# Head mixing in a queue of its own, further behind each group's norm; the last group's two norms on VectorE

## The chip, the cores and the metric

The kernel runs on one core of a Trainium2 chip. The metric is the device time of one execution in microseconds, the median of several runs. The engines are named as the profile names them: PE (TensorE), DVE (VectorE), ACT (ScalarE), POOL (GpSimd), SP (SyncE, which issues the DMAs).

## The reference, cut to what matters

The whole kernel computes eight layers on x (4096 x 128), each one added to x after a layer norm. Seven of them are not touched. The fourth one, `_L1_ffn_ref`, is attention in 4 heads of width 32, where every head has 4 query sets ("experts") over one key and value, causal over 4096 positions, and is followed by a mixing over heads:

```python
scores = einsum('bnesd,bntd->bnest', q, k) * d ** 0.5 + causal
qkv = einsum('bnest,bntd->bnesd', softmax(scores), v)          # zero where sx == 0
gs = softmax(out @ gate_w + gate_b)                            # 4 gates per head and row
mixed = einsum('bnsed,bnse->bnsd', out, gs)
hn = layernorm(mixed + resid, ln_g, ln_b)                      # over 32: "Z" below
fx = hn of the four heads side by side                         # 128 wide
hx = relu(fx @ fc1_w.T + fc1_b); hx = hx @ fc2_w.T + fc2_b     # per head of 32; zero where fx == 0
hx = layernorm(hx + fx, fnorm_g, fnorm_b)                      # over 32: "Y" below
fg = softmax(fout @ fgate_w.T)                                 # over the heads
x += fout * fg
```

## The kernel before, in words

The rows are 32 tiles of 128, in 8 groups of 4 tiles (512 rows). `heads_stage` does this layer. It goes through 4 heads times 8 groups = 32 steps (`STEPS`); step st is head st // 8, group st % 8. A step has 4 units (its query sets), taken two at a time as "w", so there are 64 w.

`Schedule` writes the order of the work by hand, as one list of events. Each engine walks through the same list and issues its own part of every event, so the list sets the order on every engine's queue, and each engine works strictly in its order. The events are:

- X, Q, V: projections of a step, split into high and low parts (POOL does the subtractions, L1924 and L1931). They are put in two steps ahead, one event per key tile from the start of a step.
- M: scores of one block of 128 rows by up to 512 keys on PE (L1727, L1730), whose row maxima DVE takes (L2060). M events run up to 84 ahead of the score events (`FULL_LEAD`), four per two key tiles in the steady state. After a unit's last M, POOL makes three half-precision parts of its maxima (L1937 to L1944, semaphore `m3_ready`), and event T, 14 M events later (`TURN_LAG`), turns them on PE (L1738). A w's score events need its T.
- E: transposed scores of one key tile for both units of w (L1753) and their exponentials on ACT (L1869). A: values times exponentials on PE (L1769). w has 4 (g + 1) key tiles in group g, so between 4 and 32.
- O: after the last A of w, ACT copies the sums (L1876), PE turns them back (L1778), DVE divides.
- G, H: gates of the step: transposes (L1786), copy, product with gate_w (L1795), softmax up to its exponential.
- Z (6 pieces, `Z_PIECES`), on POOL (L1951 to L1992): weighs and sums the query sets, adds the residual, norms over 32, writes fx, and raises `z_done`.
- For the last head alone, once per group g, the head mixing: P (PE turns fx, L1803, after `z_done`), R (fc1, L1809), K (DVE), S (fc2 on PE, L1816, then three instructions on DVE, up to L2107 with `hx_ready`), Y (5 pieces on POOL, L1998 to L2021, `y_done`), U (PE turns the normed group, L1824, after `y_done`), W (product with fgate_w, L1832), F (softmax and the addition to x).

`_close` puts two A events into the list (so one close per two key tiles) and then takes entries from the queue `late`: two if `late` holds more than 5 entries, otherwise one. `None` is an entry without work, a place holder. `_turn_back`, called one close after the end of w, adds O, and for the second w of a step appends to `late`: None, G, None, H, six Z, and in the last head None, P, None, R, None, K, None, S, None, five Y, U, None, W, None, F. Mixing of a group and the gates and norm of the next step thus share one queue, first in, first out. What is left after the last A is issued at the end with nothing beside it.

The events T O G H X Q V P R S U W all use one PSUM bank in turn (`SIDE`); each waits on PE until the one before it has been read. DVE waits for `z_done` at V (step st needs Z of step st - 4) and at O (step st needs Z of step st - 2).

Of the kernel before, what the change touches and what calls it, by code (L numbers as in the profile page):

```python
# [24 lines left out]
def over(ap, n):  # L25

    return ap.unsqueeze(2).broadcast_to([ap.shape[0], ap.shape[1], n])


def rows(ap, n):  # L30

    return ap.unsqueeze(1).broadcast_to([ap.shape[0], n, ap.shape[1]])
# [1429 lines left out]
HEADS, QS, HD = 4, 4, 32  # L1462
ROOT = float(HD) ** 0.5
STACK = 3 * HD
EPS_HEAD = 1e-8
# [6 lines left out]
STEPS = HEADS * G  # L1472
QBUFS, XBUFS = 3, 4
RING, SIDE, OUT = (4, 5, 6), 3, 7
SCORE_BANKS = 3
Z_PIECES, Y_PIECES = 6, 5


# [81 lines left out]
class Schedule:  # L1560


    def __init__(self):
        self.units = [(n, sg, e) for n in range(HEADS) for sg in range(G) for e in range(QS)]
        blocks = [("M", u, r, c) for u, (n, sg, e) in enumerate(self.units) for r in range(GT) for c in range(sg + 1)]
        ends = {}
        for i, x in enumerate(blocks):
            ends[x[1]] = i + 1
        ev, waiting, k, m, turned, projected = [], [], 0, 0, 0, 0
        self.late, self.owed = [], None  # L1570

        def projection(st):
            return [("X", st)] + [("Q", st, e) for e in range(QS + 1)] + [("V", st)]

        def maxima(upto):

            nonlocal m, turned
            while m < min(upto, len(blocks)) and blocks[m][1] // QS < projected:
                ev.append(blocks[m])
                m += 1  # L1580
                if turned < len(self.units) and m >= min(ends[turned] + TURN_LAG, len(blocks)):
                    ev.append(("T", turned))
                    turned += 1

        for st in range(2):
            ev.extend(projection(st))
        projected = 2
        coming = []
        maxima(FIRST_LEAD)
        for w in range(len(self.units) // 2):  # L1590
            n, sg, e = self.units[2 * w]
            if e == 0 and w // 2 + 2 < STEPS:
                coming += [projection(w // 2 + 2)[0], None, None, None] + projection(w // 2 + 2)[1:]
            for j in range(GT * (sg + 1)):
                if j == 0:
                    maxima(ends[2 * w + 1])
                    while turned <= 2 * w + 1:
                        ev.append(("T", turned))
                        turned += 1
                ev.append(("E", w, j, k))  # L1600
                waiting.append(("A", w, j, k))
                k += 1
                goal = 2 * k + min(FULL_LEAD, FIRST_LEAD + k)
                maxima(goal - 1)
                if coming:
                    piece = coming.pop(0)
                    if piece is not None:
                        ev.append(piece)
                        projected += piece[0] == "V"
                if len(waiting) > DELAY + 1:  # L1610
                    self._close(ev, waiting.pop(0), waiting.pop(0))
                maxima(goal)
        while waiting:
            self._close(ev, waiting.pop(0), waiting.pop(0))
        if self.owed is not None:
            self._turn_back(ev)
        ev += [x for x in self.late if x is not None]
        self.events = ev

        self.maxima = [x for x in ev if x[0] == "M"]  # L1620
        self.side = [x for x in ev if x[0] in "TOGHXQVPRSUW"]
        self.users = [x for x in ev if x[0] in "MTOGHXQVPRSUW"]
        self.turn = {x: i for xs in (self.maxima, self.side) for i, x in enumerate(xs)}
        self.rank = {}
        seen = dict.fromkeys("MTOGHXQVPRSUW", 0)
        for x in self.users:
            seen[x[0]] += 1
            self.rank[x] = seen[x[0]]

        self.dve_events = list(ev)  # L1630
        for i in range(len(self.dve_events) - 2, -1, -1):
            here, behind = self.dve_events[i:i + 2]
            if here[0] in "OVSW" and behind[0] == "M":
                self.dve_events[i:i + 2] = [behind, here]

    def _turn_back(self, ev):
        ev.append(("O", self.owed))
        if self.owed % 2:
            st = self.owed // 2
            self.late += [None, ("G", st), None, ("H", st)] + [("Z", st, i) for i in range(Z_PIECES)]  # L1640
            if self.units[self.owed * 2][0] == HEADS - 1:
                g = self.units[self.owed * 2][1]
                self.late += [None, ("P", g), None, ("R", g), None, ("K", g), None, ("S", g), None]
                self.late += [("Y", g, i) for i in range(Y_PIECES)]
                self.late += [("U", g), None, ("W", g), None, ("F", g)]
        self.owed = None

    def _close(self, ev, a, b):

        ev += [a, b]  # L1650
        _, w, j, _k = b
        for _ in range(1 + (len(self.late) > 5)):
            x = self.late.pop(0) if self.late else None
            if x is not None:
                ev.append(x)
        if self.owed is not None:
            self._turn_back(ev)
        if j == GT * (self.units[2 * w][1] + 1) - 1:
            self.owed = w


def heads_stage(core, h):

    nc = core.nc
# [2 lines left out]
         ("weights", "sx_sums", "sx_high", "sx_split", "qk_sums", "qk_high", "qk_split", "v_sums", "v_in", "m_full", "m_read",  # L1667
          "nm_ready", "m3_ready", "mt_full", "mt_read", "s_full", "exped", "pv_done", "oT_full", "oT_in",
          "po_full", "po_read", "at_ready", "at_turned", "at_copied", "gate_sums", "gate_read", "shifted", "gs_exp",
          "z_done", "fx_turned", "fxT_in", "h1_sums", "h1_in", "h1_ready", "h2_sums", "h2_read", "hx_ready", "y_done",  # L1670
          "hx_turned", "hxT_in", "fg_sums", "fg_read", "fg_shifted", "fg_exp")}
    ring_bank = lambda x: core.psum[RING[sch.turn[x] % len(RING)] if x[0] == "M" else SIDE]
    released = {"M": s["m_read"], "T": s["mt_read"], "O": s["po_read"], "G": s["at_copied"], "H": s["gate_read"],
# [2 lines left out]
    group = lambda g: slice(g * GT, (g + 1) * GT)  # L1676
    by_head = lambda ap: ap.rearrange("p t (n d) -> p (t n) d", d=HD)
    head = lambda st: st // G
# [3 lines left out]
    with nc.Block() as block:  # L1682
# [227 lines left out]
        def _(pool):  # L1910
# [8 lines left out]
            for x in sch.events:  # L1919
# [13 lines left out]
                elif x[0] == "M" and x[2] == GT - 1 and x[3] == sch.units[x[1]][1]:  # L1933
# [8 lines left out]
                    pool.drain()  # L1942
                    nc.gpsimd.tensor_tensor(m3[:, :, 2], h.nd[:, :], m3[:, :, 1], ALU.subtract)
                    pool.drain().then_inc(s["m3_ready"], 1)  # L1944
                elif x[0] == "Z":
                    _, st, piece = x
                    g, mixed, sums, hn = h.gs[:, st % 2, :, :], h.mixed[:, :, :, :], h.sums[:, :, :], h.hn[:, :, :]
                    scale = h.scale[:, :]
# [36 lines left out]
                    else:  # L1985
# [4 lines left out]
                        nc.gpsimd.tensor_tensor(h.fx[:, tiles(st), head(st) * HD:(head(st) + 1) * HD], hn,  # L1990
                                                rows(h.lnb[:, :], GT), ALU.add)
                        pool.drain().then_inc(s["z_done"], 1)  # L1992
                elif x[0] == "Y":
                    _, g, piece = x
                    hx, ysum, scale = by_head(core.xn[:, group(g), :]), h.ysum[:, :, :], h.yscale[:, :]
                    if piece == 0:
                        pool.wait_ge(s["hx_ready"], g + 1)
                        nc.gpsimd.tensor_tensor(ysum[:, :, 0:HD // 2], hx[:, :, 0:HD // 2], hx[:, :, HD // 2:HD], ALU.add)  # L1998
                        pool.drain()
                        fold(ysum, HD // 2)  # L2000
                        nc.gpsimd.tensor_scalar(scale, ysum[:, :, 0], 1.0 / HD, 0.0, ALU.mult, ALU.add)
                        pool.drain()
                    elif piece == 1:
                        nc.gpsimd.tensor_tensor(hx, hx, over(scale, HD), ALU.subtract)
                        pool.drain()
                        nc.gpsimd.tensor_tensor(ysum, hx, hx, ALU.mult)
                        pool.drain()
                    elif piece == 2:
                        fold(ysum, HD)
                        nc.gpsimd.tensor_scalar(scale, ysum[:, :, 0], 1.0 / HD, EPS_HEAD, ALU.mult, ALU.add)  # L2010
                        pool.drain()
                    elif piece == 3:
                        nc.gpsimd.tensor_tensor(scale, scale, h.halfs[:, :], ALU.pow)
                        pool.drain()
                        nc.gpsimd.tensor_tensor(hx, hx, over(scale, HD), ALU.mult)
                        pool.drain()
                    else:
                        nc.gpsimd.tensor_tensor(hx, hx, rows(h.ng[:, :], GT * HEADS), ALU.mult)
                        pool.drain()
                        nc.gpsimd.tensor_tensor(hx, hx, rows(h.nb[:, :], GT * HEADS), ALU.add)  # L2020
                        pool.drain().then_inc(s["y_done"], 1)  # L2021

        @block.vector
        def _(dve):
# [19 lines left out]
            for x in sch.dve_events:  # L2044
# [38 lines left out]
                elif x[0] == "H":  # L2083
# [6 lines left out]
                    nc.vector.tensor_reduce(h.stat[:, :], g, AX.X, ALU.max)  # L2090
                    dve.drain()
                    nc.vector.tensor_tensor(g, g, over(h.stat[:, :], QS), ALU.subtract).then_inc(s["shifted"], 1)
                elif x[0] == "K":
                    g = x[1]
                    dve.wait_ge(s["h1_in"], g + 1)
# [129 lines left out]
```

## Time and profile before

| | us |
|---|---|
| median of 3 runs | 5324.31 (5321.32 to 5331.34) |
| the profiled execution | 5320.63 |
| its span | 5318.9 |
| busy PE / DVE / ACT / POOL | 4528.3 / 3393.2 / 2905.2 / 1149.5 |

The span runs from the first to the last instruction recorded; the profiled execution's own time is 1.7 us longer. All times in rows are microseconds from the start of the span. The attention layer's last head lies at about 3190 to 3944 us.

### The profile page before, as it was taken

The page shows a single profiled execution, that of the slowest core. Times are in us where ns is not written, and L with a number is a line of the kernel's source. Part 1 is how long each engine was busy: PE and PEld are TensorE (multiplying, and loading weights), DVE is VectorE, ACT ScalarE, POOL GpSimd, SP SyncE. Part 2 cuts the span into 40 slices and gives each one's busy share as a digit, 9 for nine tenths or more (in the row PEclk, how much of TensorE's full clock was granted, in tenths as well). Part 3 has the DMA queues.
Part 4 walks back from the last instruction along what each step waited for, and adds up shares of the span by engine and source line. Part 5 has one row for each costly group of instructions (what it writes and reads, how often), then busy time and mean ns, then how long its engine had stood idle before and what let it go on. Part 6 is the DMA issues. An engine that isn't in the chain of part 4 may idle for free. (4 is left out here: it accounts for less than half of the span.)

```text
span 5318.9 us, 81992 instructions
## 1 busy us (share of the span) xinstructions
PE 4528.3 (85%) x29008; PEld 2599.3 (49%) x29008; DVE 3393.2 (64%) x5356; ACT 2905.2 (55%) x4561; POOL 1149.5 (22%) x1980
## 2 busy tenths in 40 slices
PE   7778878858999989999999998888949886785998
PEld 3666668843333333333333333333318884574665
DVE  8875578846666366664566645555439995787554
ACT  6644467745556646655555554444536564464555
POOL 6100000013311232121422214432110000002555
PEclk9989989979999989999899988999969998897999
DMA  2750134400000000000000000000014430292000
GB/s 88 268 194 0 64 111 152 153 30 1 1 1 1 1 1 1 1 1 1 1 1 1 1 1 1 1 1 1 1 64 172 160 110 12 104 335 98 0 0 16
DMA packets 33686, 285.76 MB, mean 54 GB/s; under 512 B 5989, under 2 KB 14069, under 8 KB 16810
## 3 DMA queue, kind: packets, MB, share of 16 engines
q1 hardware_dynamic: 33450, 282.82, 14.5%
q8 instruction: 123, 2.02, 0.2%
q14 instruction: 113, 0.93, 0.1%
HBM read 280.71 MB, written 2.10 MB: 53 GB/s over the span
## 5 line engine op out<-in xcount | busy, mean ns | idle before, releaser
L2060 DVE TENSOR_REDUCE l1f_pm<-banks 128x1 f32<-128x512 f32 (+3 forms) x2304 | 1365.9, 641 | 760.7 <-PE banks L1727 483.6
L1869 ACT ACTIVATE l1f_PT<-banks 128x512 f32<-128x512 f32 (+3 forms) x2304 | 1135.1, 564 | 860.7 <-PE banks L1753 650.5
L1769 PE MATMUL banks<-l1f_PT,l1f_V 128*64 128x512 f32 (+3 forms) x4608 | 1059.1, 581 | 0.0
L1727 PE MATMUL banks<-l1f_kT,l1f_qT 96*128 96x512 f16 (+3 forms) x2304 | 813.7, 389 | 30.1 <-DVE l1f_pm L2060 27.4
L1753 PE MATMUL banks<-l1f_qT,l1f_kT 99*128 99x512 f16 (+3 forms) x2304 | 701.6, 371 | 22.3 <-ACT l1f_PT L1869 19.3
L1769 PEld LDWEIGHTS banks<-l1f_PT,l1f_V 128*64 128x64 f32 x4608 | 285.1, 138 | 503.3 <-issue 251.6
L1727 PEld LDWEIGHTS banks<-l1f_kT,l1f_qT 96*128 96x128 f16 x2304 | 229.3, 101 | 504.9 <-DVE l1f_pm L2060 290.7
L1753 PEld LDWEIGHTS banks<-l1f_qT,l1f_kT 99*128 99x128 f16 x2304 | 217.5, 99 | 312.2 <-ACT l1f_PT L1869 178.4
L1342 PE MATMUL banks<-l1g_R,l1a_PT 128*128 128x129 f32 x2048 | 260.7, 281 | 32.4 <-ACT l1a_PT L1273 22.9
L1342 PE MATMUL banks<-l2g_R,l2a_PT 128*128 128x129 f32 x2048 | 258.1, 279 | 30.9 <-ACT l2a_PT L1273 26.6
L1342 PEld LDWEIGHTS banks<-l1g_R,l1a_PT 128*128 128x128 f32 x2048 | 243.6, 195 | 47.0 <-ACT l1a_PT L1273 30.1
L1342 PEld LDWEIGHTS banks<-l2g_R,l2a_PT 128*128 128x128 f32 x2048 | 241.4, 193 | 44.1 <-ACT l2a_PT L1273 37.7
L607 POOL TENSOR_TENSOR l3e_halves<-l3e_hid,l3e_halves 128x512 f16<-128x512 f32 (+1 forms) x192 | 221.4, 1155 | 179.4 <-ACT l3e_halves L556 161.8
L1937 POOL TENSOR_TENSOR l1f_m<-l1f_nm,l1f_zero 128x4 f16<-128x4 f32 x128 | 27.4, 214 | 951.9 <-DVEq L2065 948.9
L620 DVE SCALAR_TENSOR_TENSOR l3e_hid<-banks,l3e_sil 128x512 f32<-128x512 f32 (+1 forms) x192 | 132.5, 690 | 124.1 <-ACT l3e_sil L595 124.1
L872 PE MATMUL banks<-l0a_Rs,l0a_high 128*128 128x258 f16 x1024 | 177.6, 275 | 38.8 <-DVE l0a_low L896 38.8
L872 PE MATMUL banks<-l3a_Rs,l3a_high 128*128 128x256 f16 x1024 | 175.6, 275 | 37.2 <-DVE l3a_low L896 37.2
L595 ACT ACTIVATE l3e_sil<-banks 128x512 f32<-128x512 f32 (+1 forms) x192 | 114.3, 595 | 169.4 <-PE banks L286 169.4
L1273 ACT ACTIVATE l1a_PT<-banks 128x1024 f32<-128x1024 f32 x128 | 127.6, 1020 | 132.6 <-PE banks L1327 132.6
L1931 POOL TENSOR_TENSOR l1f_qT<-l1f_rest,l1f_qT 32x512 f16<-32x512 f32 x128 | 147.0, 1149 | 219.0 <-ACT l1f_rest L1854 213.5
L224 PE MATMUL banks<-ident,x_normed 128*128 128x128 f32 x256 | 47.1, 370 | 167.6 <-DVE x_normed L193 167.6
L1273 ACT ACTIVATE l2a_PT<-banks 128x1024 f32<-128x1024 f32 x128 | 128.6, 1019 | 111.1 <-PE banks L1327 104.0
(423 smaller groups left out, 7973.7 us busy)
## 6 DMA issues: line engine op xcount, KB each, us to landing
l0a_tiles<-adjT_dram SPq DMA_DIRECT2D x32, 2048.0 KB, 8.3
l1a_tiles<-adj_dram SPq DMA_DIRECT2D x32, 2048.0 KB, 8.0
l2a_tiles<-adj_dram SPq DMA_DIRECT2D x32, 2048.0 KB, 8.0
l3a_tiles<-adjT_dram SPq DMA_DIRECT2D x32, 2048.0 KB, 8.2
l3f_w<-L_ffn_w_dram SPq DMA_DIRECT2D x2, 1364.0 KB
out_dram<-x_nat SPq DMA_DIRECT2D x1, 2048.0 KB, 8.8
l2f_w<-L_ffn_expert_w_dram SPq DMA_DIRECT2D x3, 384.0 KB, 5.0
l0f_w<-L_ffn_W_dram SPq DMA_DIRECT2D x1, 1024.0 KB, 5.4
```

What stands on the lines that cost most here:

```text
L595: nc.scalar.activation(sil[0:m, c, :], core.psum[c][0:m, :], ACT.Silu, scale=1.0 / WEIGHT_UNIT).then_inc(silued, 1)
L607: nc.gpsimd.tensor_tensor(halves[0:m, b, c, 1, :], hid[0:m, b, c, :], halves[0:m, b, c, 0, :], ALU.subtract).then_inc(split, 1)
L620: nc.vector.scalar_tensor_tensor(hid[0:m, s % 2, c, :], core.psum[C + c][0:m, :], 1.0 / WEIGHT_UNIT, sil[0:m, c, :], ALU.mult, ALU.mult).t ...
L872: last = nc.tensor.matmul(core.psum[q % 2][:, 0:2 * width], high[:, q % S, block_j], Rs[:, j, :, :].rearrange("p k w -> p (k w)"), start=( ...
L1273: nc.scalar.activation(PT[:, 2 * b:2 * b + 2, :], core.banks[:, 2 * (b % 2):2 * (b % 2) + 2, :], ACT.Exp if leaky else ACT.Copy).then_inc( ...
L1342: last = nc.tensor.matmul(core.psum[4 + q % OB][:, 0:D + 1], PT[:, j // GT, j % GT * P:(j % GT + 1) * P], R[:, j, :], start=(j == 0), stop ...
L1727: last = nc.tensor.matmul(bank[:, 0:width], h.qT[0:STACK, u // QS % QBUFS, e, r * P:(r + 1) * P], h.kT[0:STACK, n % 2, c * GW:c * GW + wid ...
L1753: last = nc.tensor.matmul(bank[:, lo:GW], h.kT[:, n % 2, j * P:(j + 1) * P], h.qT[:, w // 2 % QBUFS, e + ee, lo:GW], start=True, stop=not ...
L1769: last = nc.tensor.matmul(core.psum[OUT][ee * VW:(ee + 1) * VW, lo:GW], h.V[:, n % 2, j, :], h.PT[:, k % SLOTS, ee, lo:GW], start=(j == 0) ...
L1869: nc.scalar.activation(h.PT[:, k % SLOTS, ee, lo:GW], core.psum[b % SCORE_BANKS][:, lo:GW], ACT.Exp, scale=ROOT).then_inc(s["exped"], 1)
L1931: nc.gpsimd.tensor_tensor(dst, h.rest[lo:lo + HD, sch.rank[x] % 2, :], dst, ALU.subtract)
L2060: nc.vector.tensor_reduce(h.pm[:, r, c:c + 1], ring_bank(x)[:, 0:width], AX.X, ALU.max).then_inc(s["m_read"], 1)
```

## The change

Three things are done to the order, and one to the engines.

- The mixing of a group leaves `late` and gets a queue of its own, `mixing`. It is appended when the last Z piece of its group is put into the list: 4 entries None (`Z_LAG`), P, None, R, None, K, None, S, None, five Y, 8 entries None (`Y_LAG`), U, None, W, None, F: 30 entries.
- Every close takes one or two entries from `late`, as before, and then two from `mixing`. At the end both are emptied.
- Z of the last step and Y of the last group are done by DVE, with one reduction where POOL folds halves; POOL keeps only the power -0.5 of each (and DVE takes the reciprocal of the gates' sum). In the list DVE does all of it at the first piece.
- The loop that lets DVE take a maximum ahead of a neighbouring O, V, S or W event is written another way; a single such event still moves behind one M.

```diff
+Z_LAG, Y_LAG = 4, 8
...
-        self.late, self.owed = [], None
+        self.late, self.mixing, self.owed = [], [], None
...
-        ev += [x for x in self.late if x is not None]
+        while self.late or self.mixing:
+            self._pop(ev, self.late or self.mixing)
...
-        for i in range(len(self.dve_events) - 2, -1, -1):
-            here, behind = self.dve_events[i:i + 2]
-            if here[0] in "OVSW" and behind[0] == "M":
-                self.dve_events[i:i + 2] = [behind, here]
+        for i in range(len(ev) - 1):
+            if ev[i][0] in "OVSW" and ev[i + 1][0] == "M":
+                self.dve_events[i:i + 2] = [ev[i + 1], ev[i]]
+
+    def _pop(self, ev, queue):
+        x = queue.pop(0) if queue else None
+        if x is None:
+            return
+        ev.append(x)
+        if x[0] == "Z" and x[2] == Z_PIECES - 1 and x[1] >= STEPS - G:
+            g = x[1] - (STEPS - G)
+            self.mixing += [None] * Z_LAG + [("P", g), None, ("R", g), None, ("K", g), None, ("S", g), None]
+            self.mixing += [("Y", g, i) for i in range(Y_PIECES)]
+            self.mixing += [None] * Y_LAG + [("U", g), None, ("W", g), None, ("F", g)]
...
-            if self.units[self.owed * 2][0] == HEADS - 1:
-                g = self.units[self.owed * 2][1]
-                self.late += [None, ("P", g), None, ("R", g), None, ("K", g), None, ("S", g), None]
-                self.late += [("Y", g, i) for i in range(Y_PIECES)]
-                self.late += [("U", g), None, ("W", g), None, ("F", g)]
...
         for _ in range(1 + (len(self.late) > 5)):
-            x = self.late.pop(0) if self.late else None
-            if x is not None:
-                ev.append(x)
+            self._pop(ev, self.late)
+        for _ in range(2):
+            self._pop(ev, self.mixing)
...
-                elif x[0] == "Z":
+                elif x[0] == "Z" and x[1] < STEPS - 1:
...
-                elif x[0] == "Y":
+                elif x[0] == "Z" and x[2] == 0:
+                    pool.wait_ge(s["last_var"], 1)
+                    nc.gpsimd.tensor_tensor(h.scale[:, :], h.scale[:, :], h.minus[:, 1, :],
+                                            ALU.pow).then_inc(s["last_rstd"], 1)
+                elif x[0] == "Y" and x[1] == G - 1 and x[2] == 0:
+                    pool.wait_ge(s["last_var"], 2)
+                    nc.gpsimd.tensor_tensor(h.yscale[:, :], h.yscale[:, :], h.halfs[:, :],
+                                            ALU.pow).then_inc(s["last_rstd"], 1)
+                elif x[0] == "Y" and x[1] < G - 1:
...
+                elif x[0] == "Z" and x[1] == STEPS - 1 and x[2] == 0:
...
+                    dve.wait_ge(s["gs_exp"], st + 1)
+                    dve.wait_ge(s["z_done"], st)
+                    nc.vector.tensor_reduce(scale, g, AX.X, ALU.add)
+                    nc.vector.tensor_tensor(mixed.rearrange("p r e d -> p (r e) d"),
+                                            h.at[:, st % 2, :, :, :].rearrange("p r e d -> p (r e) d"),
+                                            over(g.rearrange("p r e -> p (r e)"), HD), ALU.mult)
+                    dve.drain()
+                    nc.vector.reciprocal(scale, scale)
+                    nc.vector.tensor_reduce(hn, mixed.rearrange("p r e d -> p r d e"), AX.X, ALU.add)
+                    dve.drain()
+                    nc.vector.tensor_tensor(hn, hn, over(scale, HD), ALU.mult)
...
+                    nc.vector.tensor_tensor(hn, hn, h.sx[:, st % XBUFS, :, :], ALU.add)
...
+                    nc.vector.tensor_reduce(scale, hn, AX.X, ALU.add)
...
+                    nc.vector.tensor_scalar(scale, scale, 1.0 / HD, None, ALU.mult)
...
+                    nc.vector.tensor_tensor(hn, hn, over(scale, HD), ALU.subtract)
...
+                    nc.vector.tensor_tensor(sums, hn, hn, ALU.mult)
...
+                    nc.vector.tensor_reduce(scale, sums, AX.X, ALU.add)
...
+                    nc.vector.tensor_scalar(scale, scale, 1.0 / HD, EPS_HEAD, ALU.mult, ALU.add).then_inc(s["last_var"], 1)
+                    dve.wait_ge(s["last_rstd"], 1)
+                    nc.vector.tensor_tensor(hn, hn, over(scale, HD), ALU.mult)
...
+                    nc.vector.tensor_tensor(hn, hn, rows(h.lng[:, :], GT), ALU.mult)
...
+                    nc.vector.tensor_tensor(h.fx[:, tiles(st), head(st) * HD:(head(st) + 1) * HD], hn,
+                                            rows(h.lnb[:, :], GT), ALU.add).then_inc(s["z_done"], 1)
```

The new Y branch of DVE does the same on 128x512 elements: reduction, mean, difference, square, reduction, variance, POOL's power, then three products and sums, nine instructions of DVE with a drain between them.

## Rows read from the trace of the kernel before

**Rows 1.** The page: busy time of PE over the span, and its granted clock in 40 slices.
```profile
PE 4528.3 (85%) x29008; PEld 2599.3 (49%) x29008; DVE 3393.2 (64%) x5356; ACT 2905.2 (55%) x4561; POOL 1149.5 (22%) x1980
...
PEclk9989989979999989999899988999969998897999
```

**Rows 2.** Windows: A:B length, busy PE PEld DVE ACT POOL (instructions), granted clock, DMA share, GB/s.
```profile
2700.00:3110.00 410.00, 394.06 (x1965) 143.23 (x1963) 252.55 (x464) 245.99 (x486) 87.00 (x212) 0.99 0.00 1
3240.00:3890.00 650.00, 556.03 (x2647) 211.00 (x2647) 326.03 (x616) 323.64 (x647) 204.89 (x403) 0.94 0.00 1
3890.00:3944.00 54.00, 11.37 (x52) 7.89 (x48) 6.77 (x18) 3.51 (x7) 23.27 (x44) 0.55 0.00 0
```

**Rows 3.** Waits of PE, 3240 to 3880: who, for whom: total, times, longest.
```profile
PE banks L1824 <- POOLq L2021: 45.4, 7, 9.4
PE banks L1803 <- POOLq L1992: 10.4, 5, 3.5
...
PE banks L1803 <- DVE l1f_V L2053: 2.7, 1, 2.7
PE banks L1738 <- POOLq L1944: 2.6, 1, 2.6
```

**Rows 4.** Timeline of ACT: ends of w 44, 45 (head 3 of 4) and 62, 63.
```profile
2963.98 0.60 ACT L1876 ACTIVATE l1f_oT<-banks 128x512 f32<-128x512 f32 x1
...
3016.58 0.60 ACT L1876 ACTIVATE l1f_oT<-banks 128x512 f32<-128x512 f32 x1
...
3841.02 0.63 ACT L1876 ACTIVATE l1f_oT<-banks 128x512 f32<-128x512 f32 x1
...
3890.82 0.60 ACT L1876 ACTIVATE l1f_oT<-banks 128x512 f32<-128x512 f32 x1 [3.75 <-PE banks L1769]
```

**Rows 5.** Timeline after the last A, all engines: start, duration, instruction, idle before.
```profile
3895.03 1.23 PE L1795 MATMUL banks<-l1f_gw,l1f_atT 128*128 128x4 f32 x8 [0.78 <-ACT l1f_atT L1880]
...
3897.31 1.05 POOL L1951 TENSOR_TENSOR l1f_mixed<-l1f_at,l1f_gs 128x512 f32<-128x512 f32 x1 [64.04 <-ACT l1f_gs L1885]
...
3908.39 1.02 POOL L1983 TENSOR_TENSOR l1f_scale<-l1f_scale,l1f_minus 128x4 f32<-128x4 f32 x1
...
3911.33 1.09 PE L1803 MATMUL banks<-ident,l1f_fx 128*128 128x128 f32 x4 [15.06 <-POOLq L1992]
...
3916.84 2.05 PE L1816 MATMUL banks<-l1f_bd,l1f_h 128*128 128x128 f32 x8 [1.60 <-DVE l1f_h L2096]
...
3921.24 0.73 POOL L1998 TENSOR_TENSOR l1f_ysum<-x_normed 128x256 f32<-128x256 f32 x1 [10.11 <-DVE x_normed L2107]
...
3929.70 2.91 POOL L2013 TENSOR_TENSOR l1f_yscale<-l1f_yscale,l1f_halfs 128x16 f32<-128x16 f32 x1
...
3937.09 1.08 PE L1824 MATMUL banks<-ident,x_normed 128*128 128x128 f32 x4 [18.20 <-POOLq L2021]
```

**Rows 6.** Groups of DVE by form, 3890 to 3945: busy, mean ns.
```profile
L2128 DVE TENSOR_TENSOR x_normed<-x_normed,l1f_hg 128x512 f32<-128x512 f32 x1 | 0.7, 693 | 0.1
...
L2079 DVE TENSOR_TENSOR l1f_at<-l1f_at,l1f_kept 128x256 f32<-128x256 f32 x1 | 0.4, 425 | 0.1
...
L2122 DVE TENSOR_REDUCE l1f_hstat<-l1f_hg 128x4 f32<-128x16 f32 x1 | 0.2, 170 | 0.3 <-ACT l1f_hg L1907 0.3
```

**Rows 7.** Windows of 14 us behind U: the first and the last of seven.
```profile
3293.50:3307.50 14.00, 13.31 (x58) 6.02 (x58) 6.48 (x17) 5.42 (x11) 0.00 (x0) 0.70 0.00 1
...
3833.47:3847.47 14.00, 13.05 (x58) 5.36 (x60) 1.58 (x6) 8.58 (x17) 0.00 (x0) 0.85 0.01 1
```

**Rows 8.** Windows of 14 us behind P: the first and the last of five.
```profile
3341.43:3355.43 14.00, 14.00 (x65) 5.32 (x65) 7.93 (x14) 6.25 (x14) 1.27 (x5) 0.88 0.01 2
...
3796.82:3810.82 14.00, 10.60 (x49) 3.70 (x49) 6.46 (x11) 6.63 (x13) 0.84 (x4) 0.98 0.01 2
```

**Rows 9.** Windows of the waits before U themselves: the first and the last of seven.
```profile
3284.12:3293.50 9.38, 0.01 (x2) 0.04 (x1) 0.00 (x0) 0.00 (x0) 7.91 (x9) 0.71 0.00 0
...
3828.45:3833.47 5.02, 0.00 (x1) 0.03 (x1) 0.00 (x0) 0.00 (x0) 4.40 (x4) 0.74 0.00 0
```

More of the change, by code:

```diff
@@ L1669, in heads_stage @@
           "po_full", "po_read", "at_ready", "at_turned", "at_copied", "gate_sums", "gate_read", "shifted", "gs_exp",
-          "z_done", "fx_turned", "fxT_in", "h1_sums", "h1_in", "h1_ready", "h2_sums", "h2_read", "hx_ready", "y_done",
+          "z_done", "last_var", "last_rstd", "fx_turned", "fxT_in", "h1_sums", "h1_in", "h1_ready", "h2_sums", "h2_read", "hx_ready", "y_done",
           "hx_turned", "hxT_in", "fg_sums", "fg_read", "fg_shifted", "fg_exp")}
@@ L2092, in _ @@
                     nc.vector.tensor_tensor(g, g, over(h.stat[:, :], QS), ALU.subtract).then_inc(s["shifted"], 1)
+                elif x[0] == "Z" and x[1] == STEPS - 1 and x[2] == 0:
+                    st = x[1]
+                    g, mixed, sums, hn = h.gs[:, st % 2, :, :], h.mixed[:, :, :, :], h.sums[:, :, :], h.hn[:, :, :]
+                    scale = h.scale[:, :]
+                    dve.wait_ge(s["gs_exp"], st + 1)
[9 more added lines that the diff above has]
+                    nc.vector.tensor_tensor(hn, hn, over(scale, HD), ALU.mult)
+                    dve.drain()
+                    nc.vector.tensor_tensor(hn, hn, h.sx[:, st % XBUFS, :, :], ALU.add)
+                    dve.drain()
+                    nc.vector.tensor_reduce(scale, hn, AX.X, ALU.add)
+                    dve.drain()
+                    nc.vector.tensor_scalar(scale, scale, 1.0 / HD, None, ALU.mult)
+                    dve.drain()
+                    nc.vector.tensor_tensor(hn, hn, over(scale, HD), ALU.subtract)
+                    dve.drain()
+                    nc.vector.tensor_tensor(sums, hn, hn, ALU.mult)
+                    dve.drain()
+                    nc.vector.tensor_reduce(scale, sums, AX.X, ALU.add)
+                    dve.drain()
+                    nc.vector.tensor_scalar(scale, scale, 1.0 / HD, EPS_HEAD, ALU.mult, ALU.add).then_inc(s["last_var"], 1)
+                    dve.wait_ge(s["last_rstd"], 1)
+                    nc.vector.tensor_tensor(hn, hn, over(scale, HD), ALU.mult)
+                    dve.drain()
+                    nc.vector.tensor_tensor(hn, hn, rows(h.lng[:, :], GT), ALU.mult)
+                    dve.drain()
+                    nc.vector.tensor_tensor(h.fx[:, tiles(st), head(st) * HD:(head(st) + 1) * HD], hn,
+                                            rows(h.lnb[:, :], GT), ALU.add).then_inc(s["z_done"], 1)
+                elif x[0] == "Y" and x[1] == G - 1 and x[2] == 0:
+                    g = x[1]
+                    hx, ysum, scale = by_head(core.xn[:, group(g), :]), h.ysum[:, :, :], h.yscale[:, :]
+                    dve.wait_ge(s["y_done"], g)
+                    dve.wait_ge(s["hx_ready"], g + 1)
+                    nc.vector.tensor_reduce(scale, hx, AX.X, ALU.add)
+                    dve.drain()
+                    nc.vector.tensor_scalar(scale, scale, 1.0 / HD, None, ALU.mult)
+                    dve.drain()
+                    nc.vector.tensor_tensor(hx, hx, over(scale, HD), ALU.subtract)
+                    dve.drain()
+                    nc.vector.tensor_tensor(ysum, hx, hx, ALU.mult)
+                    dve.drain()
+                    nc.vector.tensor_reduce(scale, ysum, AX.X, ALU.add)
+                    dve.drain()
+                    nc.vector.tensor_scalar(scale, scale, 1.0 / HD, EPS_HEAD, ALU.mult, ALU.add).then_inc(s["last_var"], 1)
+                    dve.wait_ge(s["last_rstd"], 2)
+                    nc.vector.tensor_tensor(hx, hx, over(scale, HD), ALU.mult)
+                    dve.drain()
+                    nc.vector.tensor_tensor(hx, hx, rows(h.ng[:, :], GT * HEADS), ALU.mult)
+                    dve.drain()
+                    nc.vector.tensor_tensor(hx, hx, rows(h.nb[:, :], GT * HEADS), ALU.add).then_inc(s["y_done"], 1)
```

## The prediction

> **What bounds the kernel now.** I read the page first. PE is busy 85% of the span, more than any other engine, and its granted clock is below full in most slices [rows 1]. The change touches only the attention layer, so the next view is the table of windows, with the last head set against the head before it. In 2700 to 3110 PE is busy 394.1 of 410 us (96%), at clock 0.99: PE is the bound there, and nothing that POOL does late reaches it. In the last head, 3240 to 3890, PE is busy 556.0 of 650 us (86%), at 0.94, with DVE and ACT at 50% each: something holds PE back that is not their work. In the last 54 us PE has 11.4 us of work and POOL 23.3: a serial chain without cover [rows 2].
>
> The view of waits names what holds PE: seven waits before U for the end of Y on POOL, 45.4 us, and five before P for the end of Z on POOL, 10.4 us. One wait of P, 2.7 us, is put down to V: P follows V in the side bank, and V's copies on DVE wait for a `z_done` that comes late because Z of that step stands in `late` behind the mixing of the group before [rows 3]. While PE waits before U, DVE and ACT do nothing in the first and the last of those windows, and POOL works [rows 9]. All of this is PE time lost, since PE is in order and everything else feeds on it.
>
> **Why the waits are as long as they are.** A w of 28 key tiles took 3016.58 - 2963.98 = 52.6 us, so 1.88 us per key tile and 3.76 us per close; the last w, of 32 tiles and with no M left, took 49.8 us, 1.56 per tile and 3.11 per close [rows 4]. From S to U there are 8 entries in `late`, 4 closes when two are taken: 15.0 us. The work needs from S (3916.84) to U (3937.09) 20.2 us [rows 5]. The shortage is 5.2 us, and the measured mean is 45.4 / 7 = 6.5. From H to P there are 8 entries too, 15.0 us, against 3911.33 - 3895.03 = 16.3 us of work: shortage 1.3, measured 10.4 / 5 = 2.1. The model of closes fits, so I use it for the new order.
>
> **The change part by part.**
>
> *U further behind Y.* From S to U there are now 14 entries and their order within pairs makes it 7 closes: 26.3 us at 3.76, against 20.2 needed. The wait goes, with 6 us to spare. The last group that has cover has Z's last piece at close 8 of the 32 of its step, S at 13 and U at 20. The M events end 42 key tiles (84 / 2), 21 closes, before the end, so these closes are the quick ones: 7 x 3.11 = 21.8 us against 20.2, still nothing or a wait of a microsecond. Gain 45.4 us, of which 43 are kept if the last group's U waits for 2.
>
> *P further behind Z.* Z's pieces are now taken one per close once `late` is down to 5. H to P becomes: H in close 3, Z in 4 to 8, P in close 10, 7 closes, 26.3 us against 16.3. The wait goes. Since Z of step st no longer stands behind the mixing of group st - 1, `z_done` comes earlier for V and O, and the wait through V goes as well. Gain 10.4 + 2.7 = 13.1 us; the bound on the other side is the 2.7 staying, because another reader of the side bank is late there.
>
> *The clock.* Behind each U wait the granted clock is at its lower level for part of the time although PE is nearly fully busy. In windows of 14 us behind the seven U the means are 0.70, 0.77, 0.80, 0.82, 0.88, 0.88 and 0.85 [rows 7]. With levels 1 and 0.5 a mean of m is 2 (1 - m) of the window at the lower one: 2 x 1.30 x 14 = 36.4 us. PE there does half the work, so 18.2 us are lost. Behind five P the means are 0.88, 0.78, 0.88, 0.88 and 0.98, which is 8.4 us lost by the same sum [rows 8]; I take 5 of it, because projections stand near and 0.99 in the head before shows that dips also come without these waits [rows 2]. Term 23 us; bounds 0 (the clock falls at the same places for another reason) and 26.6.
>
> The first wait window has clock 0.71 and the last 0.74 with PE at rest [rows 9]: low clock there costs nothing, and for that reason I count behind the waits only. The Trainium skill (TensorE: Matmul & The Clock Gate, Terms) prices the loss as the throttled time times one minus the ratio, wherever it lies. By that rule the stretch's 0.94 against 0.99 would be 32 us lost and not 23, and the time 5224. The trace speaks for counting less, as above.
>
> *Last Z on DVE.* Today it is 3911.33 - 3897.31 = 14.0 us on the path [rows 5]. The new chain has 15 instructions on DVE and the power on POOL. A 128x512 instruction costs 0.69, a 128x256 one 0.425, a tiny one 0.17 [rows 6]; 128x128 then is about 0.425 - 0.135 = 0.29 (an estimate: the slope between the two is 0.268 per 256 columns). Sum: product 0.69, strided reduction 0.69, seven element-wise ones 2.03, two reductions 0.58, four tiny ones 0.69, power 1.02 [rows 5], together 5.70, and 0.08 between each two (the idle time before such instructions shows as 0.1 [rows 6]), 1.2. That is 6.9 us: gain 7.1. The strided reduction has no row; at the contiguous price it is 0.69, at twice that the gain is 6.4.
>
> *Last Y on DVE.* Today 3937.09 - 3921.24 = 15.85 us, of which the power is 2.91 [rows 5]. New: seven instructions of 128x512 at 0.69, two tiny ones, the power 2.91, gaps 0.8: 4.85 + 0.34 + 2.91 + 0.8 = 8.9. Gain 6.9. Together 14.0 us, all on the path, since the 54 us have nothing beside them; the next layer's norm starts right behind. What is late next there is the chain P, R, K, S, U, W, F itself, at the lower clock as now (0.55 in rows 2), which the change leaves alone.
>
> The row says that POOL is only 1.05 / 0.69 = 1.5 times slower for one 128x512 product [rows 5, 6]. The Trainium skill (GPSIMD Engine Reference, 3.1 Elementwise) has 1.96. By that ratio, and without the saving of folds, the two norms would take (13.0 + 12.9) / 1.96 + 3.9 = 17.1 us and not 15.8, and the tail's gain would be 12.8 and not 14.0.
>
> *The rest.* DVE gets 24 instructions and loses none before the tail: it delays nothing, as the list ends there. POOL's two powers wait for DVE, with nothing queued behind them but the layer's end. The rewritten loop changes the order only where two of O, V, S, W stand side by side before an M: a maximum later by one 0.7 us instruction, between 0 and 1 us in all. No DMA moves. A close now can carry a late entry or two and two of mixing, so POOL can have a piece of Z and two of Y in one close, which is the new risk: I set 3 us for waits that it makes, with bounds 0 and 20 (first rival).
>
> **Sum.** 43.4 + 13.1 + 23.2 + 14.0 - 3 = 91 us. The profiled execution would go from 5320.6 to 5230. It lies 3.7 us below the median of the runs, and 5324.3 - 91 = 5233 is what I forecast for the median. Cross-check from the other side: at the head before's 96% and clock, the 556 us of PE less 26 for the clock are 530 / 0.96 = 552, but the last 40 us have no M and go at 0.9, so about 556 + 10 = 566 against 650: a gain of 84 before the tail's 14. It agrees within 8 us.
>
> **The rivals.**
>
> 1. *T behind Y.* POOL now works on Y (16 us) while PE goes on, and the parts of the maxima of a unit that ends meanwhile wait in POOL's queue. T comes 14 M events, 3.5 closes, 13.2 us, later. If a unit ends as Y starts, T waits 16 - 13 = 2.9 us, in seven groups 20 us instead of the 3 in the sum, and the time is 5250. For it: a wait of T for POOL exists, once, 2.6 us [rows 3]. Against it: pieces of Y alternate with other events, and Z and Y are spread more thinly than now.
> 2. *The waits half remain,* because POOL's backlog (Z of the next step interleaved with Y of this one) makes Y end later than the lag gives: half of 56 and half of the clock term stay, 14 + 2.7 + 28 + 11 = 56, time 5268. Against it: POOL is busy only 205 of 650 us [rows 2].
> 3. *Only the tail.* PE resumes but the next engine binds; 5310. Against it: DVE and ACT at 50% of the stretch, and 96% PE in the head before [rows 2].
> 4. *Slower.* The same queueing as in rival 1, but T's wait is the whole of Y, 15.9 us, in each of seven groups: 111 us lost against 79 + 14 won, 5342. It is slower from a T wait of 13.3 us per group. Since TURN_LAG alone gives 13.2 us, this needs POOL to be late by a whole close or two beyond Y everywhere.
> 5. *All of the low clock comes back.* The mean of 0.94 over 650 us against 0.99 is 65 us at the lower level [rows 2]; if the order, not only the waits, makes them, 32.5 us come back and not 23, and the time is 5224. Against it: 18 of these us lie inside the waits, with PE at rest, as the first and last of them show [rows 9].
> 6. *The lags do nothing,* as when Y simply starts later by as much: 5310, as in rival 3. The entries between S and U are counted above, so it is unlikely.
>
> **How the numbers follow.** Forecast 0.58 (5228 to 5257 by the bounds of the clock term, and within 8 us by the rest of the sum). Rival 1 0.14, rival 2 0.10, rivals 3 and 6 together 0.05, rival 4 0.03, rival 5 0.10. Range for 8 in 10: 5212 to 5268; below 5212 and above 5268 I leave about 1 in 10 each. What this kernel's measurement can tell from no change is about 0.2%, 10.6 us: rivals 3 and 6 lie just outside it, so faster 0.95, same 0.02 (a half of rivals 3 and 6), slower 0.03 (rival 4).
>
> **What would show it.** Right: in the waits of PE over the last head, U for POOL and P for POOL are gone or under 3 us together, and the wait through V too; the granted clock from 3240 on is 0.97 or more; end of w 63 comes at about 3813 and not 3891; from ACT's exponential of the gates to P 7 us, from `hx_ready` to U 9 us. Wrong: a row of T (L1738) waiting for POOL above 5 us says rival 1; U waits of 3 us each say rival 2; PE busy near 90% with no waits named and a clock of 0.94 says that the clock term was not tied to these waits.

## The result, and the profile after

| | us |
|---|---|
| before, median of 4 runs | 5323.06 (5321.32 to 5331.34) |
| changed, median of 4 runs | 5248.57 (5247.92 to 5250.69) |
| ratio | 0.9858, 95% interval 0.9846 to 0.9871 |
| span of the profiled execution, before and changed | 5318.9 and 5246.6 |

The change takes 74 us off; forecast were 91, 5233 us with 5212 to 5268 as range.

The page of the changed kernel, to be read against [rows 1]: PE has the same 29008 instructions, and its share of the span rose by a point. POOL has 42 instructions fewer and DVE 24 more.

```profile
PE 4519.9 (86%) x29008; PEld 2590.4 (49%) x29008; DVE 3401.7 (65%) x5380; ACT 2904.8 (55%) x4561; POOL 1136.8 (22%) x1938
```

The waits of PE in the last head of the changed kernel (3252 to 3834), to be read against [rows 3]. The transposes of U are now L1831 and those of P L1810; POOL, V and `y_done` release neither of them any more. The 1.4 us at U are two waits for the side bank, which ACT had not yet read. What is left is small, and one line is new: a projection (L1716) that waits 3.4 us for POOL.

```profile
PE banks L1734 <- DVE l1f_pm L2075: 8.2, 9, 1.8
PE banks L1760 <- ACT l1f_PT L1876: 7.8, 22, 0.7
...
PE banks L1745 <- POOLq L1951: 3.8, 2, 2.6
PE banks L1716 <- POOLq L1932: 3.4, 1, 3.4
...
PE banks L1831 <- ACT l1f_atT L1887: 1.4, 2, 0.7
```

**A ledger (a sum by terms) between two events that both kernels have.** ACT's copies at the end of w 51 and w 63 bound the same work: 3247.32 to 3890.82 before, 3252.62 to 3833.69 changed. One window over each stretch, the first line before, the second changed (columns as in [rows 2]):

```profile
3247.32:3890.82 643.50, 549.48 (x2615) 208.66 (x2613) 320.34 (x606) 318.27 (x638) 199.30 (x390) 0.94 0.00 1
```

```profile
3252.62:3833.69 581.07, 536.46 (x2615) 201.02 (x2613) 319.35 (x606) 317.09 (x638) 204.78 (x392) 0.97 0.00 1
```

The same 2615 PE instructions take 62.4 us less. PE's idle time (length less busy) falls from 94.0 to 44.6, by 49.4; its busy time falls by 13.0. The instructions are the same and the granted clock is higher, 0.97 for 0.94, so I put this down to the clock. Its records in the trace have 81.9 us at the lower level before, with PE busy in 61.5 of them, and 34.1 in the changed kernel, with PE busy in 32.2; at half speed the difference in the busy part, 61.5 - 32.2, is worth half of it, 14.7 us. In what follows a dip is such a stretch at the lower level. The three kinds of wait in [rows 3] held 58.5, so the other waits grew by 58.5 - 49.4 = 9.1 us.

From the end of w 63 to the first instruction of the next layer (L173, 3944.90 before and 3874.76 changed) it was 54.1 us and is 41.1: 13.0 less. The profiled spans differ by 72.3 = 62.4 + 13.0 + 2.2 (after this layer) + 1.5 (before it) - 6.8 (heads 0 to 2). The last three are not the change's: the order of the work there is the same in both kernels (see the end).

**The tail**, in time, against [rows 5]: start, duration, instruction, idle before. The chain now goes through DVE, with POOL for the power alone.

```profile
3841.20 0.17 DVE L2115 TENSOR_REDUCE l1f_scale<-l1f_gs 128x4 f32<-128x16 f32 x1 [0.28 <-ACT l1f_gs L1892]
...
3842.14 0.99 DVE L2121 TENSOR_REDUCE l1f_hn<-l1f_mixed 128x128 f32<-128x512 f32 x1
3843.20 0.29 DVE L2123 TENSOR_TENSOR l1f_hn<-l1f_hn,l1f_scale 128x128 f32<-128x128 f32 x1
...
3845.89 1.02 POOL L2002 TENSOR_TENSOR l1f_scale<-l1f_scale,l1f_minus 128x4 f32<-128x4 f32 x1 [53.43 <-DVE l1f_scale L2137]
...
3848.11 1.09 PE L1810 MATMUL banks<-ident,l1f_fx 128*128 128x128 f32 x4 [7.91 <-DVE l1f_fx L2143]
...
3858.04 0.69 DVE L2151 TENSOR_REDUCE l1f_yscale<-x_normed 128x16 f32<-128x512 f32 x1
...
3861.61 2.90 POOL L2006 TENSOR_TENSOR l1f_yscale<-l1f_yscale,l1f_halfs 128x16 f32<-128x16 f32 x1 [14.70 <-DVE l1f_yscale L2161]
...
3866.91 1.09 PE L1831 MATMUL banks<-ident,x_normed 128*128 128x128 f32 x4 [11.25 <-DVE x_normed L2167]
```

Z takes 3848.11 - 3841.20 = 6.9 us and Y 3866.91 - 3858.04 = 8.9, both as forecast. In the first row DVE starts Z with the sum of the gates; the row of 0.99 us is the strided reduction.

### The profile page after: what moved, and what is told of

Same layout as the page of the kernel before. It is cut to its first block and busy times, and to the rows that moved or that the text cites. A ratio compares the mean times of both kernels' runs of the same rounds, so it can differ in the third digit from the quotient of the medians.

```text
span 5246.6 us, 81951 instructions
## 1 busy us (share of the span) xinstructions
PE 4519.9 (86%) x29008; PEld 2590.4 (49%) x29008; DVE 3401.7 (65%) x5380; ACT 2904.8 (55%) x4561; POOL 1136.8 (22%) x1938
## 5 line engine op out<-in xcount | busy, mean ns | idle before, releaser
L1342 PE MATMUL banks<-l1g_R,l1a_PT 128*128 128x129 f32 x2048 | 260.9, 282 | 32.5 <-ACT l1a_PT L1273 23.0
```

What stands on the lines that cost most here:

```text
L1342: last = nc.tensor.matmul(core.psum[4 + q % OB][:, 0:D + 1], PT[:, j // GT, j % GT * P:(j % GT + 1) * P], R[:, j, :], start=(j == 0), stop ...
```

## The experiments

In each, "waits" are PE's for POOL in the last head, and "w 51 to w 63" is the stretch of the ledger (643.5 before, 581.1 changed).

**The two halves apart.** x1 keeps the changed scheduler and gives the last Z and Y back to POOL; x2 keeps the old scheduler and has the last Z and Y on DVE.

```diff
# x1, on the changed kernel (and the two DVE branches taken out)
-                elif x[0] == "Z" and x[1] < STEPS - 1:
+                elif x[0] == "Z":
...
-                elif x[0] == "Y" and x[1] < G - 1:
+                elif x[0] == "Y":
```

> The new queue with its lags, but the last Z and Y stay on POOL. Theory (the parts add up): the waits of PE before U and P inside the head are gone as in the changed kernel, the last 54 us stay as they were, so 5323 - 62 = 5261 us and about 13 us more than the changed kernel. Rival (the norms on DVE also matter before the end, or the queue only works with them): not within 5 us of 5261.

> The old single queue, but the last Z and Y on DVE as in the changed kernel. Theory: only the tail shortens, 54.1 to about 41 us, so 5323 - 13 = 5310 us, with U waits of 45 us and P waits of 10 us as before. Rival: if part of the gain inside the head came from DVE, less than 13 us is seen here or more than 62 in the other half.

Measured: x1 5262.99 (ratio 0.9883, 0.9867 to 0.9900), x2 5308.9 (0.9970, 0.9959 to 0.9982). The shares add up: 61.0 + 15.1 = 76.1 us against 74.5 and 78.9 for the changed kernel, in its runs above and in those of x11 below. The waits of PE in x2, tail included:

```profile
PE banks L1825 <- POOLq L2030: 45.4, 7, 9.4
PE banks L1825 <- DVE x_normed L2161: 11.2, 1, 11.2
PE banks L1804 <- POOLq L1993: 10.4, 5, 3.5
PE banks L1804 <- DVE l1f_fx L2137: 7.9, 1, 7.9
```

The U and P waits inside the head are those of [rows 3] to a tenth; the two last ones, 18.2 and 15.1 us in [rows 5], now end with DVE at 11.2 and 7.9. In x1 it is the other way round: no waits inside, 18.2 and 15.1 at the end, and w 51 to w 63 in 581.05 us. From the end of w 63 to L173 it is 55.2 us in x1 and 40.0 in x2, for 54.1 before and 41.1 changed: the norms on DVE save 14.1 us with the old queue and 14.2 with the new one, and the new queue costs 1.1 there.

**Is it the distance from S to U?** x3 takes the eight empty entries out and keeps all else, x8 keeps four of them.

```diff
-Z_LAG, Y_LAG = 4, 8
+Z_LAG, Y_LAG = 4, 0      # x3
+Z_LAG, Y_LAG = 4, 4      # x8
```

> The changed kernel with Y_LAG = 0 and all else kept: S to U is 3 closes in all seven groups (7 in the changed kernel; 3 or 4 before, where groups with 3 waited 9.4, 7.2 and 8.7 us and groups with 4 waited 5.4, 4.9, 4.8 and 5.0). Theory (the number of closes between S and U sets the wait): seven waits of about 8.4 us, 59 us, plus some 10 to 15 us of half clock, so 5249 + 72 = 5321 us; no P waits. Rival (the separate queue as such, by taking Z out from behind the mixing, is what removes the waits): few U waits, and a time below 5270.

> The changed kernel with Y_LAG = 4: S to U is 5 closes. Waits by closes so far: 3 closes 6.7 to 11.3 us, 4 closes 4.8 to 5.4 us, 7 closes none. Theory (one close is worth 3.4 to 3.8 us of wait): 1 to 2 us in each of seven groups, about 10 us, with 2 to 3 us of clock, so 5249 + 12 = 5261 us. Rival (any lag above 4 closes is enough, because Y is then no longer bunched with other POOL work): no waits, 5249.

Measured: x3 5316.03 (0.9982, 0.9973 to 0.9992), x8 5263.76 (0.9887, 0.9870 to 0.9903). In x3 seven U waits are back, with no P wait for Z:

```profile
PE banks L1831 <- POOLq L2036: 63.0, 7, 11.3
```

The expectation was 59 us. w 51 to w 63 takes 647.5 us, 4.0 more than before, so the 8 us that x3 is below before come from the last norms, which it has too: a queue of its own, by itself, gives nothing. The number of closes decides:

| closes from S to U | U waits inside the head, us |
|---|---|
| 3 (three groups before) | 9.4, 7.2, 8.7 |
| 3 (x3) | 8.7, 11.2, 11.3, 8.7, 6.7, 6.8, 9.7 |
| 4 (four groups before) | 5.4, 4.9, 4.8, 5.0 |
| 5 (x8) | 1.6, 0, 7.3, 0.3, 0, 0, 2.4 |
| 7 (changed) | 0.7, 0, 0, 0, 0.7, 0, 0 |

The 0.3 of x8 is a wait for DVE and the two 0.7 are waits for ACT; all others are for POOL.

x8's total of 11.3 us for POOL is what was forecast, its spread is not: one group has 7.3. The timeline of POOL in x8 shows why. Pieces of Y of group 2 (`ysum`, `x_normed`) and of Z of the next step (`sums`, `hn`, `fx`) take turns in POOL's queue, so that Y, 15.9 us when alone [rows 5], takes from 3433.2 to 3454.1:

```profile
3437.47 1.04 POOL L2021 TENSOR_TENSOR l1f_ysum<-x_normed 128x512 f32<-128x512 f32 x1
3438.65 1.43 POOL L1923 TENSOR_TENSOR l1f_sums<-l1f_sums 128x64 f32<-128x64 f32 x4
...
3441.22 1.02 POOL L1990 TENSOR_TENSOR l1f_scale<-l1f_scale,l1f_minus 128x4 f32<-128x4 f32 x1
3442.39 2.55 POOL L1923 TENSOR_TENSOR l1f_ysum<-l1f_ysum 128x256 f32<-128x256 f32 x5
...
3450.83 0.46 POOL L1997 TENSOR_TENSOR l1f_fx<-l1f_hn,l1f_lnb 128x128 f32<-128x128 f32 x1
3451.46 1.26 POOL L2033 TENSOR_TENSOR x_normed<-x_normed,l1f_ng 128x512 f32<-128x512 f32 x1 [0.18 <-issue]
```

This is the second rival's mechanism. It exists; with eight empty entries the distance covers it, as no U of the changed kernel waits for POOL.

**What are the clock's dips worth?** x4 and x5 put unread work on PE into the U waits of the kernel before.

```diff
# x4: 24 transposes of the identity; x5: n fp32 products of 128x512, n = 10, 5, 8, 5, 9, 5, 5 by group
                     bank = ring_wait(x)
+                    for i in range((10, 5, 8, 5, 9, 5, 5, 0)[g]):
+                        nc.tensor.matmul(bank[:, :], core.xT[:, i % 8 * P:(i % 8 + 1) * P], core.xT[:, 0:GW], ...)
                     pe.wait_ge(s["y_done"], g + 1)
```

> The kernel before, with 24 transposes of the identity put on PE into the bank of U ahead of each of the seven U waits inside the head (about 3.8 us of work at full clock inside waits of 4.8 to 9.4 us; nothing reads them). The U waits get shorter by what they fill and end at the same moment. Theory of the prediction (half clock behind U costs 18 us): low clock behind U is gone, 5323 - 18 = 5305 us, at least -10. Rival (the dips belong to the order of the work, or to other small gaps): same time as before within 5 us, dips still there. If the filler itself costs: above 5323.

> The kernel before, with the U waits inside the head filled nearly whole: 10, 5, 8, 5, 9, 5 and 5 products of 128x512 in fp32 (real data, nothing reads them; about 0.85 to 1.0 us each at full clock) ahead of the waits of 9.4, 5.4, 7.2, 4.9, 8.7, 4.8 and 5.0 us. In x4_filled_waits 24 transposes filled only 2.8 us of each wait, 2 to 6.5 us of rest stayed, and so did six of seven dips of the clock, so it said nothing on their price. Theory (the clock behind U falls because PE rests before U; the ledger of the changed kernel says 13 us for all dips that went): the windows behind U read 0.95 or more and the time falls by 8 to 15 us, to 5309 to 5316. Rival (the dips are not tied to the rest): dips stay, time 5324 or more. If the filler overshoots by a microsecond per wait, that takes up to 7 us of the gain back.

Measured: x4 5324.16 (0.9997, 0.9988 to 1.0007), x5 5311.62 (0.9972, 0.9962 to 0.9982), 14.4 us under its own runs of before. The 14 us behind the first U, x4 and then x5, against the first of [rows 7]:

```profile
3299.13:3313.13 14.00, 13.31 (x58) 6.02 (x58) 6.48 (x17) 5.42 (x11) 0.00 (x0) 0.71 0.00 1
```

```profile
3300.18:3314.18 14.00, 12.47 (x74) 5.91 (x76) 9.69 (x23) 6.42 (x15) 0.00 (x0) 1.00 0.00 1
```

x4 filled only 2.8 us of each wait; 2.0 to 6.5 us of rest stayed, and so did six dips of seven. It told nothing on their price. x5 left 0 to 0.8 us; behind its seven U the clock is 1.00 six times and 0.94 once, although U starts no earlier relative to `y_done`. w 51 to w 63, in the columns of the ledger:

```profile
3254.02:3882.18 628.16, 575.49 (x2709) 218.67 (x2707) 319.66 (x606) 317.14 (x637) 199.90 (x390) 0.98 0.00 1
```

That is 15.3 us less than before, with PE doing more work. The U waits shrank by 42.2 us, which the unread products fill; less these, PE's busy time is 533.3 us, 16.2 less than before. So the rest before U lowers the clock behind it, and that alone costs about 15 us.

**Are the four empty entries ahead of P needed?** x6 has Z_LAG = 0.

> The changed kernel with Z_LAG = 0: P comes with Z's last piece, H to P is 5 closes in the closest groups (7 in the changed kernel, 4 before, where five P waits of 1.7 to 3.5 us stood). Theory (spacing by closes): 5 closes are 18.8 us against 16.3 us of work, so at most small P waits, together under 5 us, and the time within 5 us of the changed kernel's 5249. Rival (P needs the four empty entries because Z's last piece itself is issued only just before P): five or more P waits of 2 to 4 us, time 5260 or more.

Measured: 5245.62 (5234.96 to 5253.99; 0.9856, 0.9839 to 0.9872), level with the changed kernel by the median. Its runs lie far apart, two at 5235 and 5238 and two at 5253 and 5254, and the profile is of the lowest. In it the first P waits 4.1 us and one U 2.3, and w 51 to w 63 takes 578.5 us. In four groups P is five closes behind H; the first of them waits and the other three do not. The empty entries before P buy nothing that shows.

**The tail, and a version that combines what helped.** x7 fills the last P and U waits with 4 and 6 unread products. x9 replaces POOL's two powers by a root on ACT and a reciprocal on DVE. x10 is x9 with Z_LAG = 0 and 4 and 5 products. x11 is the changed kernel again, on the chip of x9 and x10.

```diff
# x9 (the same for yscale; POOL's two branches do nothing)
+                    if st == STEPS - 1:
+                        act.wait_ge(s["last_var"], 1)
+                        nc.scalar.activation(h.scale[:, :], h.scale[:, :], ACT.Sqrt).then_inc(s["last_rstd"], 1)
...
                     dve.wait_ge(s["last_rstd"], 1)
+                    nc.vector.reciprocal(scale, scale)
+                    dve.drain()
```

> The changed kernel, with 4 and 6 unread products of 128x512 in fp32 on PE ahead of the last P and the last U, inside waits of 7.9 and 11.3 us. Theory (the tail's PE work runs at the lower clock only because PE rests there): P 1.09 to 0.65, R 2.04 to about 1.3, S 2.04 to 1.3, U 1.08 to 0.65 and W 1.84 to 1.23 us, together 3 us less, 5246. Rival (the short waits for ACT and DVE between them bring the clock down anyway, or the filler runs at the lower clock and overshoots): same or up to 3 us more.

> The changed kernel, but the two powers of the last group (POOL, 1.02 and 2.90 us, on the path) become a square root on ACT and a reciprocal on DVE (about 0.23 + 0.18 us and two handovers each). Theory (they stand on the path one for one, and ACT's table load falls into its idle time): the last norms take 6.4 and 6.5 us instead of 6.9 and 8.9, the tail 38 us instead of 41, time 5246. Rival (a table load of 1.3 us each way is on the path): tail 40 to 41 us, no change.

> The changed kernel with Z_LAG = 0, the root on ACT, and 4 and 5 unread products ahead of the last P and U. Theory (the parts add up): 2.6 us inside the head (the time from w 51 to w 63 was 578.5 in x6 against 581.1), 2.8 of the root, 1.3 of the filler, so about 6 to 7 us under the changed kernel, 5242. Rival (the gains are smaller than how the clock's dips fall in a run): not told apart from the changed kernel.

> The changed kernel itself, beside the two above on the same chip. 5248.6 us; the time up to the last head should again differ between profiles by several us (it was 5.3 us longer than before in the changed kernel's first profile, with the same order of instructions there), if that difference is the clock's and not the change's.

Measured: x7 5248.59 (0.9853, 0.9836 to 0.9869), x9 5243.72 (0.9849, 0.9835 to 0.9862), x10 5236.63 (0.9836, 0.9822 to 0.9849), x11 5245.48 (0.9853, 0.9838 to 0.9868). The tails, from the end of w 63 to L173: x7 39.7, x9 38.4, x10 34.9 us, for 41.1. x9's gain in time, 1.8 us under x11, cannot be told from none, as its runs (5237.08 to 5246.55) overlap with those of x11; the tail, 2.7 us shorter where 3 were expected, shows it. The load of the root's table on ACT is hidden. In the timeline of ACT in x9 it starts right behind the exponential, 4.6 us ahead of the root that needs it:

```profile
3836.50 1.28 ACT L1895 ACT_TABLE_LOAD   x1
...
3841.15 0.20 ACT L1895 ACTIVATE l1f_scale<-l1f_scale 128x4 f32<-128x4 f32 x1 [3.37 <-DVE l1f_scale L2139]
```

In x7 the filler gave 1.3 us of the 3 expected in the tail, and nothing in the median: P and U ran at the upper level (0.66 and 0.65 us for 1.09 both), R at 1.74, but S and W stayed at 2.05 and 1.84. In x10 R and S are 1.10 and 1.13 as well, and W still 1.84. x10 is 8.9 us under x11, where 6 to 7 were expected. Its profile has 6.2 from the tail and 5.3 from w 51 to w 63 (575.8). x6 has the same order in that stretch and took 578.5, so of the 5.3 only 2.6 were seen twice, and the rest is where the dips fell. Its runs (5230.99 to 5241.19) lie below all of x11's (5244.78 to 5249.24), though the intervals against before overlap. It beats the kernel before and the changed one; against x9, whose runs it overlaps, that is not shown.

## Why the prediction was right, by its steps

The forecast was 91 us; the rows give 75.4 for the same terms, and the medians 74.

| term | forecast | measured | where |
|---|---|---|---|
| U waits | 43.4 | 45.4 | gone in all groups, no rest in the last |
| P and V waits | 13.1 | 13.1 | gone |
| clock | 23.2 | 13.0 | busy time of the ledger |
| last Z and Y | 14.0 | 13.0 | end of w 63 to L173 |
| new waits | -3 | -9.1 | idle time of the ledger |

- *The model of closes* was right and carried the forecast. It is better than I knew: I took S to U as four closes everywhere before, but by the lists of events it is three in three groups. By the model three closes are 8.9 us short and four 5.2; measured were 7.2 to 9.4 and 4.8 to 5.4. It also gave x3 (63.0 us of waits for 59) and x8's sum. One count was wrong without harm: P comes seven closes behind H in three groups only, and 13 to 19 in the other four, since 30 entries of `mixing` take 15 closes and the early groups' steps are shorter than that. What two bunches of POOL work do to each other is not in the model.
- *The clock term* is the mis-sized one, 23.2 for 13.0 measured. Its sources did go. In the changed kernel the 14 us behind the seven U have a mean of 0.78 once, behind the first at 3329.85, and 1.00 six times; behind the seven P inside the head they have 1.00. The part behind U, 18.2 us, is borne out by x5, which gets about 15. But I took all as returned and set nothing against it, and the changed kernel has dips in other places. Its trace has nine in the stretch: three between 3310 and 3350, 13.6 us together, where the new wait below and the first U lie, and six more, each at or just behind a wait of PE of 0.7 to 2.6 us at V, T or M. With PE busy in 32.2 us at the lower level, about 16 us are still lost. So 13.0 net came back, inside the bounds of 0 and 26.6.
- *New waits* were set at 3 and are 9.1, the other miss. The list of waits gives, against before: 3.4 a projection behind POOL, 1.2 T behind POOL (2.6 before, 3.8 now), 1.9 M for DVE, 1.0 scores for ACT, the rest short waits for copies of the mixing. I had named POOL with Z and Y in one close as the risk and T as what would suffer. What suffered most was the next projection: X's subtraction (L1931) stood behind Y and the maxima of a unit. POOL in the changed kernel, and PE behind it:

```profile
3311.27 1.27 POOL L2035 TENSOR_TENSOR x_normed<-x_normed,l1f_nb 128x512 f32<-128x512 f32 x1
3312.72 0.22 POOL L1944 TENSOR_TENSOR l1f_m<-l1f_nm,l1f_zero 128x4 f16<-128x4 f32 x1 [0.18 <-issue]
...
3314.17 1.14 POOL L1931 TENSOR_TENSOR l1f_sxs<-l1f_sx,l1f_sxs 32x512 f16<-32x512 f32 x1 [0.18 <-issue]
...
3315.51 0.63 PE L1716 MATMUL banks<-l1f_sxs,l1f_wqs 96*96 96x512 f16 x1 [3.41 <-POOLq L1932]
```

- *The last norms* gave 7.1 and 7.0 us, 14.1 for 14.0. The strided reduction, which had no row, takes 0.99 us where a contiguous one of the new Y, 128x16 from 128x512, takes 0.69; that is within its bounds. The last microsecond went on PE: the chain's transposes of the gates take 1.08 us and H 1.84, where H took 1.23 in [rows 5], because the clock fell a little earlier relative to the end of the head. x1, which has the new queue and the old norms, shows the same 1.1 us.
- *The rivals.* Rival 1 (T behind Y) cost 1.2 us, not 20. Rival 2 is real in x8, in one group, and away at this lag. Rivals 3, 4 and 6 are excluded by the ledger. Rival 5 (all low clock returns, 32.5 us) is excluded by the 13.0 of the busy time and by the 34.1 us that stay at the lower level. By the rule of the Trainium skill (TensorE: Matmul & The Clock Gate, Terms), which prices all throttled time alike, the dips that went would be worth (81.9 - 34.1) / 2 = 23.9 us, an estimate; with the low-clock time in which PE is busy it is 14.7, and 13.0 were measured, so this case bears out counting the busy part alone. The ratio of 1.96 in the Trainium skill (GPSIMD Engine Reference, 3.1 Elementwise) put the two norms at 17.1 us, an estimate, and the rows at 15.8; they measured 15.8.
- *The signs that I had set* came as said in the waits. The clock's 0.97 did too. The end of w 63 came at 3833.7, not 3813. The sum itself gives 3890.8 - 76.7 = 3814.1; of the 19.6 us to that, 16.3 are the two misses, less the 2.0 more at U, and 5.3 the later end of w 51.

That the dips behind U were tied to PE's rest is shown by x5. That the queue needs both its separation and its lag is shown on one side: the lag is necessary (x3). Whether the old queue with a lag alone would do as well was not run. What makes the new dips between 3310 and 3350, the 3.4 us wait or the projections, was not tested.

## What to carry to other kernels

When several engines walk one written order, count the distance between a producer's and its reader's place in it, in units of the bottleneck's pace, and compare it with the producer's chain: here one close was 3.8 us, and the mean U wait was 1.6 us at five closes, 5.0 at four and 8.4 at three. Moving the reader later costs nothing so long as nothing else waits for it, but the slow engine now works while others need it, so look at what else stands in its queue, above all short jobs that release the bottleneck. A wait of PE costs more than its length: price the clock behind it too, but count only what the new order will not lose elsewhere.

## What the runs showed that I had not expected

- *A profile's start differs by more than 10 us for the same order of work.* The event lists of all these kernels are the same up to a point in the last head, yet w 51 ends at 3247.3 before, 3252.6 changed, 3249.4 in x11 (the same kernel), 3243.2 in x6 and 3254.6 in x7. Between before and changed the offset comes in jumps of 1.5 to 1.7 us, at the starts of the first two heads and near the end of the second. A stretch between two common events is the better ruler: w 51 to w 63 is 581.07, 581.05 and 581.06 in the changed kernel, x1 and x11. It is not exact either: x6 and x10 have one order there and took 578.5 and 575.8.
- *A rest of the same length went with a lower clock in one place and not in another.* In x4 the U wait cut to 2.07 us had a mean of 1.00 in the 14 us behind it, and the one cut to 2.18 us 0.76. Filling the waits in part showed no gain in the median, filling them nearly whole 14 us.
